# Reordering the work around the last score products of an attention and FFN pipeline, and computing silu in one ScalarE pass

**Profile.** How to read it: one execution, slowest core, us unless ns; L and a number is a source line. 1 busy time by engine, 2 the same in 40 slices (tenths; PEclk the granted TensorE clock), 3 DMA queues, 4 the chain that set the end, 5 groups by cost and what they waited for, 6 DMA issues and landing times.

```text
span 870.9 us, 12754 instructions
## 1 busy us (share of the span) xinstructions
PE 733.4 (84%) x4514; PEld 527.7 (61%) x4514; DVE 643.1 (74%) x1442; ACT 434.6 (50%) x1198; POOL 179.6 (21%) x367
## 2 busy tenths in 40 slices
PE   1769588989998989989997999899998899788654
PEld 0446366757675767756674767577766677566421
DVE  1596759588958896788958895889688886858444
ACT  0103537473657356664746365836575474737310
POOL 0208024011410233013401141023301340013000
PEclk9959699989998999989998999899998999889967
DMA  8300420050003210140005000321023000500000
GB/s 324 136 1 0 142 77 2 4 175 23 31 1 114 81 37 1 58 137 8 31 9 170 23 31 2 122 72 38 1 76 119 7 7 16 173 13 7 1 13 0
DMA packets 25443, 49.64 MB, mean 57 GB/s; under 512 B 2715, under 2 KB 6052, under 8 KB 24740
## 3 DMA queue, kind: packets, MB, share of 16 engines
q1 hardware_dynamic: 24340, 45.34, 15.6%
q10 hardware_dynamic: 1040, 3.49, 1.0%
HBM read 13.16 MB, written 2.11 MB: 18 GB/s over the span
## 4 chain that ended last, share of the span: by engine, by line
PE 54%; DVE 17%; ACT 15%; DMA 6%; issue 5%; POOL 2%; SPq 1%; POOLq 0%; ACTq 0%; DVEq 0%
PE big L618 8%; PE small L686 7%; DMA pg<-pst 5%; PE big L552 5%; PE big L535 5%; PE small L535 5%; PE big L716 4%; PE small L641 4%; ACT sqb L939 3%; PE big L475 3%; ACT ot L1007 3%; PE small L671 2%; ACT pst L918 2%; PE big L451 2%; DVE mx L1193 2%
## 5 line engine op out<-in xcount | busy, mean ns | idle before, releaser
L918 ACT ACTIVATE pst<-big,nb 128x256 f32<-128x256 f32 x256 | 117.9, 474 | 50.1 <-DVE nb L1196 25.8
L618 PEld LDWEIGHTS big<-w_mix,pg 128*128 128x128 f32 x1024 | 121.9, 193 | 24.1 <-DVE an L1265 16.8
L618 PE MATMUL big<-w_mix,pg 128*128 128x128 f32 x1024 | 125.3, 278 | 6.5 <-DVE an L1265 6.5
L1193 DVE TENSOR_REDUCE mx<-big 128x4 f32<-128x1024 f32 x64 | 78.3, 1223 | 30.6 <-PE big L552 30.5
L552 PE MATMUL big<-qk_t 64*128 64x256 f32 x512 | 76.7, 420 | 20.4 <-ACT qk_t L901 20.4
L1221 DVE TENSOR_REDUCE var<-sqb 128x64 f32<-128x1024 f32 x64 | 77.6, 1214 | 11.3 <-ACT sqb L939 11.3
L939 ACT ACTIVATE sqb<-big 128x1024 f32<-128x1024 f32 x64 | 64.8, 1013 | 41.3 <-PE big L618 41.3
L1265 DVE TENSOR_TENSOR an<-big,rstd 128x1024 f32<-128x1024 f32 x64 | 78.4, 1224 | 2.2
L552 PEld LDWEIGHTS big<-qk_t 64*128 64x128 f32 x512 | 46.0, 194 | 46.5 <-ACT qk_t L901 28.2
L1186 DVE TENSOR_SCALAR pst<-pst,rr 128x256 f32<-128x256 f32 x256 | 72.7, 349 | 0.0
L641 PE MATMUL small<-w_qkv,xnv 128*128 128x512 f32 x128 | 61.0, 599 | 5.5 <-DVE h L1365 5.5
(11 more groups left out here) (200 smaller groups left out, 1233.8 us busy)
## 6 DMA issues: line engine op xcount, KB each, us to landing
pg<-pst SPq DMA_DIRECT2D x128, 256.0 KB
w_qkv<-in_w_qkv SPq DMA_DIRECT2D x1, 3072.0 KB
xt<-in_x_t SPq DMA_DIRECT2D x8, 256.0 KB, 2.9
xr<-in_x_tok SPq DMA_DIRECT2D x8, 256.0 KB, 2.7
out<-h SPq DMA_DIRECT2D x16, 128.0 KB
an<-in_gate_t ACTq DMA_DIRECT2D x1, 1024.0 KB, 7.9
an<-in_up_t ACTq DMA_DIRECT2D x1, 1024.0 KB, 10.2
an<-in_down_t ACTq DMA_DIRECT2D x1, 1024.0 KB, 12.8
```

The lines of the kernel that those rows point to most:

```text
L618: last = mm(mix_place(n)[:, i * P:(i + 1) * P], pg[:, hf * (IB // 2) + i, it * T + jt * P:it * T + (jt + 1) * P], w_mix[:], start=True, st ...
L918: last = A(pst[:, g % 2, h % GH, it, :], big[p % 2][:, (j * TT + it) * T:(j * TT + it + 1) * T], ACT.Exp, bias=nb[:, h, it:it + 1], scale= ...
L1193: V.reduce_max(mx[:, hs, :], big[p % 2][:, :].rearrange("p (h t l) -> p h t l", h=2, t=TT), AX)\
```

**Timings so far.**

| what | value |
|---|---|
| time, median of 3 runs | 875.35 us (871.98 to 877.17) |
| the profiled execution: its time, its span | 872.76 us, 870.9 us |
| granted TensorE clock, mean | 0.927 |
| PE busy (matmul) | 733.4 us, 84% of the span |
| DVE busy | 643.1 us, 74% |
| ACT busy | 434.6 us, 50% |
| POOL busy | 179.6 us, 21% |
| chain that ended last, by engine | PE 54%, DVE 17%, ACT 15%, DMA 6% |

**Computes.**

```python
# per image: x (B=8, F=64, L=256, H=4), MODEL=256
# 1. token mixer
q, k, v = proj(Wq), proj(Wk), proj(Wv)            # (n, 256, 256)
ew, ek = exp(w_bias * local_mask), exp(k)
y = sigmoid(q) * einsum('ts,nsd->ntd', ew, ek * v) / einsum('ts,nsd->ntd', ew, ek)
h = layernorm(y @ out_w + out_b + x) * ln_g + ln_b
h = concat([cls_tok, h])                           # 257 tokens
# 2. attention with re-attention, 16 heads of 64
q, k, v = split(layernorm(h) @ w_qkv)
attn = softmax(q @ k.T / 8)
attn = einsum('bhij,hg->bgij', attn, reattn_w)     # mix the heads
attn = layernorm_over_heads(attn, eps=1e-3) * ln_gamma + ln_beta
h = h + (attn @ v) @ w_out + b_out
# 3. FFN, activations quantized to 8 bits, weights to -1, 0, 1
x = layernorm(h)
gate, up = silu(bitlinear(x, w_gate)), bitlinear(x, w_up)   # 256 -> 1024
h = h + bitlinear(gate * up, w_down)
```

**Change tried.** On TensorE, half of the mixer's k and v product of image b + 2 goes ahead of the last `dots`, the other half and the first two attend groups of the second tile go between the turned FFN input, the gate and the up product. The turned FFN input of the first tile goes to a part of bank 2 and no longer waits for exponentials. VectorE's `mixer_in` moves ahead, to after the last maximum, and ScalarE's `mixer_exp` to ahead of the gate's activation. The activation, before a tanh of half the argument on ScalarE and (1 + tanh) times the gate on VectorE, is a Silu on ScalarE, with its table set loaded explicitly.

```diff
@@ pe: scores
-            def scores(b, first_project=None):
+            def scores(b, first_project=None, before_last=None):
...
                 for p in pairs[1:]:
                     if p < HP - 1:
                         qk(p + 1)
+                    elif before_last:
+                        before_last()
                     dots(p)
@@ pe: the wait of mix_heads 1 and 2 on the FFN of the image before
-                    pe.wait_ge(ff["dve"].sem, ff["dve"].at(b - 1, (("t", "hh")[n - 1], 1)))
+                    if n == 1:
+                        pe.wait_ge(ff["act"].sem, ff["act"].at(b - 1, ("silu", 1)))
+                    else:
+                        pe.wait_ge(ff["dve"].sem, ff["dve"].at(b - 1, ("hh", 1)))
@@ pe: turn_x, gate_up
+                    ahead = st is ff and tt == 0 and not is_(b, B - 1)
...
-                    elif not is_(b, B - 1):
-                        pe.wait_ge(act_s.sem, act_s.at(b + 1, ("e", HP - 2)))
                     pe.wait_ge(st["dve"].sem, st["dve"].at(b, ("q2", tt)))
                     for c in range(MC):
-                        last = nc.tensor.transpose(big0_bf[:, c * P:c * P + rows],
+                        last = nc.tensor.transpose(turned_x(ahead)[:, c * P:c * P + rows],
...
-                def gate_up(tt):
+                def gate_up(tt, parts=(0, 1)):
...
-                    for k, w in enumerate((w_gate, w_up)):
-                        if k and st is ff and tt == 0 and not is_(b, B - 1):
-                            pe.wait_ge(act_s.sem, act_s.at(b + 1, ("e", HP - 1)))
+                    for k in parts:
+                        w = (w_gate, w_up)[k]
+                        if st is ff and tt == 0 and not is_(b, B - 1):
+                            pe.wait_ge(act_s.sem, act_s.at(b + 1, ("e", HP - 2 + k)))
@@ both: where the turned input goes (bank2_bf is bank 2 as bf16)
+        def turned_x(ahead):
+            return bank2_bf[:, T * 2:T * 2 + MC * P] if ahead else big0_bf[:, 0:MC * P]
@@ pe: iteration
                 if do_scores:
-                    scores(b + 1, lambda: project(b, 0))
+                    scores(b + 1, lambda: project(b, 0), (lambda: mixer_kv(b + 2, [0])) if do_mixer else None)
...
                 turn_x(0)
-                gate_up(0)
+                if do_mixer:
+                    mixer_kv(b + 2, [1])
+                attend(b, 1, 0)
+                gate_up(0, [0])
+                attend(b, 1, 1)
+                gate_up(0, [1])
                 if do_scores:
                     turn_class(b + 1)
-                if do_mixer:
-                    mixer_kv(b + 2)
-                for g in range(NO):
-                    attend(b, 1, g)
+                attend(b, 1, 2)
+                attend(b, 1, 3)
@@ act: the gate's activation and the order
-            def ffn_tanh(b, st, rows, tt):
+            def ffn_silu(b, st, rows, tt):
+                if tt == 0:
+                    nc.scalar.preload_act_table_set("silu_and_others")
                 act.wait_ge(st["pe"].sem, st["pe"].at(b, ("g", tt)))
-                act.wait_ge(st["dve"].sem, st["dve"].at(b, ("cgh", tt)))
-                A(sqb[0:rows, tt, :], big[0][0:rows, :], ACT.Tanh, scale=cg_half[0:rows, tt:tt + 1])\
+                act.wait_ge(st["dve"].sem, st["dve"].at(b, ("cg", tt)))
+                A(sqb[0:rows, tt, :], big[0][0:rows, :], ACT.Silu, scale=cg[0:rows, tt:tt + 1])\
...
-                ffn_tanh(b, ff, P, 0)
-                attend(b, 1, 0)
                 if do_mixer:
                     mixer_exp(b + 2)
-                for g in range(1, NO):
+                ffn_silu(b, ff, P, 0)
+                for g in range(NO):
                     attend(b, 1, g)
@@ dve: scores takes after_last (mixer_in of b + 2) and runs it after the last maximum
+                        if p == HP - 1 and after_last:
+                            after_last()
                         if p > 2:
                             normalise(p // 2 - 1, 1)
@@ dve: ffn_quant, ffn_h
-                V.tensor_scalar(cg_half[r, c], cg[r, c], 0.5, None, ALU.mult).then_inc(s.sem, 1)
...
-                V.tensor_tensor(cgu[r, c], cg_half[r, c], cu[r, c], ALU.mult).then_inc(s.sem, 1)
...
-                dve.wait_ge(st["act"].sem, st["act"].at(b, ("tanh", tt)))
-                V.scalar_tensor_tensor(out=w, in0=w, scalar=1.0, in1=big[0][r, :], op0=ALU.add, op1=ALU.mult)\
-                    .then_inc(s.sem, 1)
-                dve.wait_ge(s.sem, s.at(b, ("t", tt)))
+                dve.wait_ge(st["act"].sem, st["act"].at(b, ("silu", tt)))
                 dve.wait_ge(st["pe"].sem, st["pe"].at(b, ("gu", tt)))
                 V.tensor_tensor(w, big[1][r, :], w, ALU.mult).then_inc(s.sem, 1)
@@ dve: iteration
-                    ffn_h(b, ff, P, 0, lambda: mixer_in(b + 2))
+                ffn_h(b, ff, P, 0)
@@ before the first round (pe; dve in the same way)
-            scores(0)
+            scores(0, None, lambda: mixer_kv(1, [0]))
+            mixer_kv(1, [1])
             turn_class(0)
-            mixer_kv(1)
```

More of the change, by code:

```diff
@@ L227, in build @@
         cg = sb("cg", [P, TT])
-        cg_half = sb("cg_half", [P, TT])
-        cgu = sb("cgu", [P, TT])
         ah = sb("ah", [P, TT])
@@ L255, in build @@
         bank3_bf = bank[3].bitcast(BF16)
+        bank2_bf = bank[2].bitcast(BF16)
         big0_bf = big[0][:, :].bitcast(BF16)
+        def turned_x(ahead):
+            return bank2_bf[:, T * 2:T * 2 + MC * P] if ahead else big0_bf[:, 0:MC * P]
         s_w1 = sem("s_w1")
@@ L272, in ffn_stages @@
             each = range(tiles)
-            x_part = ["st", "ag", "ve", "n", "am", "amc", "sx", "q1", "q2", "cg", "cgh", "cu", "cgu"]
-            h_part = ["t", "hh", "ah", "th", "s2", "s2u", "cd", "r1", "r2"]
+            x_part = ["st", "ag", "ve", "n", "am", "amc", "sx", "q1", "q2", "cg", "cu"]
+            h_part = ["hh", "ah", "th", "s2", "s2u", "cd", "r1", "r2"]
             return dict(
                 pe=stage(f"pe_{tag}", [(x, tt) for tt in each for x in ("xt", "g", "gu", "ht", "dn")]),
-                act=stage(f"act_{tag}", [(x, tt) for tt in each for x in ("xt", "tanh", "ht")]),
+                act=stage(f"act_{tag}", [(x, tt) for tt in each for x in ("xt", "silu", "ht")]),
                 dve=stage(f"dve_{tag}", [(x, 0) for x in x_part + h_part] + [(x, tt) for tt in each[1:] for x in x_part]
@@ L445, in _, with mixer_kv @@
             mm = nc.tensor.matmul
-            def mixer_kv(b):
+            def mixer_kv(b, tiles=range(TT)):
                 pe.wait_ge(s_xt, 16 * (b + 1))
-                for st in range(TT):
+                for st in tiles:
                     for c in range(MC):
@@ L805, in iteration @@
                 attend(b, 0, 3)
+                turn_x, gate_up, turn_h, down = ffn(b, ff, P, TT)
                 if do_scores:
-                    scores(b + 1, lambda: project(b, 0))
+                    scores(b + 1, lambda: project(b, 0), (lambda: mixer_kv(b + 2, [0])) if do_mixer else None)
                 else:
                     project(b, 0)
-                turn_x, gate_up, turn_h, down = ffn(b, ff, P, TT)
                 turn_x(0)
-                gate_up(0)
+                if do_mixer:
[4 more added lines that the diff above has]
+                gate_up(0, [1])
                 if do_scores:
                     turn_class(b + 1)
-                if do_mixer:
-                    mixer_kv(b + 2)
-                for g in range(NO):
-                    attend(b, 1, g)
+                attend(b, 1, 2)
+                attend(b, 1, 3)
                 if do_mixer:
@@ L1018, in ffn_x @@
                 act.wait_ge(st["pe"].sem, st["pe"].at(b, ("xt", tt)))
+                ahead = st is ff and tt == 0 and not is_(b, B - 1)
                 A(xqt[:, :, tt * P:tt * P + rows],
-                  big0_bf[:, 0:MC * P].rearrange("p (c l) -> p c l", c=MC)[:, :, 0:rows],
+                  turned_x(ahead).rearrange("p (c l) -> p c l", c=MC)[:, :, 0:rows],
                   ACT.Copy).then_inc(st["act"].sem, 1)
-            def ffn_tanh(b, st, rows, tt):
+            def ffn_silu(b, st, rows, tt):
+                if tt == 0:
+                    nc.scalar.preload_act_table_set("silu_and_others")
                 act.wait_ge(st["pe"].sem, st["pe"].at(b, ("g", tt)))
-                act.wait_ge(st["dve"].sem, st["dve"].at(b, ("cgh", tt)))
-                A(sqb[0:rows, tt, :], big[0][0:rows, :], ACT.Tanh, scale=cg_half[0:rows, tt:tt + 1])\
+                act.wait_ge(st["dve"].sem, st["dve"].at(b, ("cg", tt)))
+                A(sqb[0:rows, tt, :], big[0][0:rows, :], ACT.Silu, scale=cg[0:rows, tt:tt + 1])\
                     .then_inc(st["act"].sem, 1)
@@ L1051, in iteration @@
                 ffn_x(b, ff, P, 1)
-                ffn_tanh(b, ff, P, 1)
+                ffn_silu(b, ff, P, 1)
                 if do_scores:
@@ L1078, in _ @@
             ffn_x(0, fc, B, 0)
-            ffn_tanh(0, fc, B, 0)
+            ffn_silu(0, fc, B, 0)
```

(21 more changed lines are left out.)

**After the run.** Change in run time: -1.1%.

The changed kernel takes 865.57 us, median of 4 (864.78 to 866.23), against 875.44 us before (871.98 to 877.17). The ratio is 0.9892, with a 95% interval of 0.986 to 0.9923: 9.9 us, or 1.1%, faster. The profiled execution took 864.78 us, its span is 863.0 us. Ratios are taken from runs in the fast state alone, which leaves out two slow ones among all that follow, one of the kernel with ten fillers (876.5 us) and one of the kernel before (881.9 us).

The account below looks back on a forecast made before the run. TensorE holes and its low clock at the scores' end, then ScalarE's order, were taken to bound the rounds that prepare a next image. 6.5 rounds x 2 us + 3 us = 16 us, less 1 us: 860 us, 849 to 871 (8 in 10).

Parts of the forecast that it names:

- the 15 us forecast: Whole kernel: 6.5 rounds x 2 us + 3 us = 16 us, with 1 us taken off, giving 860 us.
- 2 us for each of 6.5 rounds: Rounds preparing a next image: everything from the mixer's query product to the FFN's second tile comes about 2 us earlier.
- 1 us off for the new hole: TensorE before the third attend group: a new hole of about 2.9 us, costing 1 us of the whole gain.
- the losing side: New hole holds clock low into mixer's sums, tanh needs own table load twice a round: about 880 us; slower 0.07.
- 1.9 us were forecast: ScalarE's first attend copy of the second tile: ends near 381.2 against 383.1 before.
- 2.1 us were: TensorE, the mixer's query product: ends near 384.5 against 386.6 before.
- The last exponentials end about 0.7 us earlier: ScalarE at the end of the scores: VectorE's maximum starts 0.4 us earlier, the last exponentials end 0.7 us earlier.
- Half a round more: The sum took 6.5 rounds at 2 us each, out of seven rounds that prepare a next image.
- The pass taken off VectorE: 3 us, in the tail: VectorE's removed 1.20 us pass: mostly slack in the rounds, counts about three times in the tail, 3 us.

Follow-up runs that it names:

- ten fillers: The changed kernel plus ten 256-column products nobody reads, before the third attend group in six rounds with a mixer: 862.9 us, median of three, ratio 0.9881.

**Why the prediction was right, and what its terms missed.**

The prediction said 860 us, from 849 to 871, and faster; measured were 865.6 us against 875.4 us. The direction is right, the gain of 9.9 us is two thirds of the 15 us forecast. What kept it there is a new idle stretch of TensorE and the low clock behind it, 14.7 us in six rounds.

**The causes of the gain.** There are two, and their shares are known only roughly. The new order put work that stood behind the last scores into TensorE's holes among them. In the six us at the last scores TensorE was busy 3.06 us at a granted clock of 0.68 before, and 5.34 us at 1.00 after. Counted from the start of a round to the sum of its second tile with the residual (the scores part), the six rounds with a mixer got 6.8 us shorter in all (358.2 to 351.3 us, 1.1 us a round), of the 7.9 us between the two profiled spans, and with tanh and VectorE's pass put back and the new order kept they stayed 6.0 us shorter (352.1 us). The other cause is silu, which takes the pass off VectorE: with the tanh and the pass put back alone the kernel took 871.7 us, 6.1 us more than the 865.6 us, so by total time silu has the larger part.

**The term that was mis-sized: 2 us for each of 6.5 rounds, with 1 us off for the new hole.** The sum had each round 2 us shorter, and took 1 us off the whole for an idle stretch of TensorE that the new order would open. This hole was foreseen at about 2.9 us and came at 2.97 us, in all six rounds: the third attend group of the second tile waits for a ScalarE copy that stands behind the mixer's exponentials, the table load and silu. What it would cost was put at 1 us in all, and at 2 us a round only on the losing side. The clock fell behind it in five of the six profiled rounds, and the two attend groups and the query product took 4.5 to 5.8 us in place of 3.2 us, counted from the start of the first to the end of the last. In the middle round that stands for the others the first attend copy ended 1.5 us earlier than before, counted from the start of the round, where 1.9 us were forecast, but the query product ended only 0.35 us earlier, where 2.1 us were: the two groups and the query product had taken 4.7 us. With the hole filled by six products that nobody reads, and the same wait, the six rounds were 8.5 us shorter; that is the low clock. With the first two copies put ahead of the table load, which takes the wait away too, they were 14.7 us shorter, and the kernel took 851.5 us. So in these profiled executions the low clock cost 8.5 us and the wait some 6 us more.

**The round where the clock stayed up is the one that was forecast.** In the first round the same hole of 2.97 us was followed by full clock, and its scores part got 2.6 us shorter (59.5 to 56.9 us). With the six useless products, where the clock held in every round, the six scores parts took 56.8 to 58.4 us, 2.6 us less than before on average. The 2 us a round were right, if anything low, for a kernel whose clock holds.

**"The last exponentials end about 0.7 us earlier" was wrong.** The maximum did come 0.4 us earlier in the middle round, as forecast, but the last exponentials then stood 0.60 us for a buffer that a DMA was still reading. Counted from the start of the round they ended at 41.65 us before and 41.57 us after; over the six rounds they gained 0.3 us on average. The prediction reckoned this step with TensorE and VectorE alone, and left out the wait of the same ScalarE instructions on a DMA, which ScalarE's timeline of before shows at earlier pairs of the same round:

```profile
366.63 0.47 ACT L918 ACTIVATE pst<-big,nb 128x256 f32<-128x256 f32 x1 [1.64 <-DMA pg<-pst]
...
372.51 0.47 ACT L918 ACTIVATE pst<-big,nb 128x256 f32<-128x256 f32 x1 [0.76 <-DMA pg<-pst]
```

**Half a round more was counted than there was.** The seventh round, without a mixer product, was counted half. It has nothing to put ahead of the last scores, and took 54.0 us against 53.3 us before. The setup has the new order too, and no gain shows there either (147.3 us against 146.5 us): the query product stood 2.48 us and then ran at the low clock, 2.08 us in place of 1.03 us. Both differences are within what executions of the same code differ by.

**The pass taken off VectorE: 3 us, in the tail.** The place was right, and the size about right by the profiled spans: the last round and the class rows gave 2.1 us, and the stretches of the other rounds behind the second tile's residual 0.5 us. With tanh and the pass put back alone, the tail was 2.5 us longer, and the six scores parts grew by 0.8 us in all, so the pass ran in slack there, as forecast. By total time the pass cost 6.1 us, more than these parts account for. Once the copies are put ahead and the hole is closed, the same pass costs 1.1 us a round (336.6 to 343.3 us), because VectorE then has no idle time from the activation to the mixer's reciprocal, where it had idled 2.52 us in the middle round and 1.1 us in the first, whose clock held. The slack came from the hole and the low clock behind it.

**The losing side**, some 880 us, needed the hole to hold the clock low into the mixer's sums, and a table load of its own for the mixer's tanh. The low clock came, but ended before the sums or just behind their start: they took 3.6 to 3.9 us, and 3.7 us where the clock had held. The load didn't: the trace shows 9 loads at silu's line and 8 ahead of the logarithm, 17 in the rounds and the class rows, against 16 before, the one more being for the class rows.

**What stays open** is the split of the 9.9 us in total time: with the new order and tanh the kernel took 871.7 us, from 866.1 to 875.7 over 10 runs, and its ratio of 0.9967 reaches from 0.9931 to 1.0002. The order's share by total time is therefore anywhere from nothing to some 6 us. With the first two copies put ahead as well, which closes the hole, and still with tanh, the kernel took 864.0 us against 871.9 us for the kernel before beside it (ratio 0.989, 0.9852 to 0.9929): an order without the hole gains clear of the noise, without silu.

**What to carry to other kernels.**

When work is pulled ahead to fill a hole, look at what it leaves bare behind: here ScalarE's order (table load and silu ahead of two short copies) turned the pulled-ahead products into a new hole, and putting the short copies that release TensorE first was worth more than the whole change (14 us against 10). Price a TensorE hole by the products that follow it at the lower clock, not by its idle time alone. And slack measured on one engine belongs to the present bottleneck: a pass that is free while a hole stands costs its full length once the hole is closed.

**What the hardware showed that was not expected.**

- Behind the same hole of 2.97 us the clock was low in five of six rounds, and at full in one; with tanh put back it was low in that first round too. Before the change it fell in each of these rounds, in the middle one to 0.68 over the six us of the last scores, though no idle stretch of TensorE ahead of the fall was longer than 1.56 us. Behind the hole the same 16 matmuls took 1.19 us at full clock (2.4 GHz) and up to 2.03 us at the lower level (1.2 GHz). The Trainium skill, page "TensorE: Matmul & The Clock Gate", section "Part 1: The HAM clock gate (the "warmup" mystery)", says that the chip's watch on TensorE's activity runs freely and doesn't start with the kernel. By that rule the outcome depends on where the hole falls; these rounds don't speak against it, and no run here shows that it is the reason.
- A table load took 1.28 us, and silu started 0.02 us after it (375.71 + 1.28 us, then 377.01 us). The Trainium skill, page "ScalarE: Activation LUTs", section "What ACT_TABLE_LOAD costs", adds some 1.38 us for a drain to each switch; no such time shows here, neither ahead of the load nor between it and the activation.
- A silu and a tanh pass over 128 x 1024 take the same time, 1.11 us each.
- A product with a 64-column weight and a 256-column input, in float32, ran as two matmuls, 0.23 us each in a row of twelve (2.80 us), so a filler must be sized in the trace's matmuls and not in the program's.
